# A token-matching attention and expert layer: one matmul for four mask blocks, and matmuls that nobody reads

## The edit

The mask is computed for four blocks at once. `units`, `sides` and `others` are laid out on 32 partitions (MU = 4 slots x 8 units): partition p belongs to slot p // 8 and unit p mod 8. `others` has a part for each of four slots, filled only on that slot's partitions, so that one bf16 matmul of 512 columns writes the mask of four blocks into a whole bank; it opens the accumulation, and the energies are added to it. The flags and `sides` (now 2 x 128 elements on 32 partitions) are worked out by DVE later, behind a wait for the new semaphore `s_mask`. POOL builds the new constants behind `s_consts`, with another sequence of operations; PE and DVE wait for `s_order`, raised earlier, ahead of the rank step, and for `s_consts` ahead of the chunk loop. A new helper `run_idle(k)` issues k fp16 matmuls of 512 columns into bank `mm[3]` that nobody reads. It is called with 17 and, behind a wait for `s_moved`, with 10 ahead of the first transposes; with 11 behind the projection; and with 8 behind the router's logits.

```diff
+MS = 4
+MU = MS * CG
...
-        iota_q8 = sb("iota_q8", [CG, CG])
-        units = sb("units", [CG, HEADS, GT], BF16)
-        others = sb("others", [CG, HEADS, GT], BF16)
-        sides = sb("sides", [CG, CG, HEADS, GT], BF16)
-        nbq = sb("nbq", [CG, CG], BF16)
+        iota_q8 = sb("iota_q8", [MU, 2])
+        slot_of = sb("slot_of", [MU, 4])
+        unit_of = sb("unit_of", [MU, HEADS, GT], BF16)
+        units = sb("units", [MU, HEADS, GT], BF16)
+        others = sb("others", [MU, MS, P], BF16)
+        sides = sb("sides", [MU, 2, P], BF16)
+        nbq = sb("nbq", [MU, 2], BF16)
+        q8r = sb("q8r", [MU, 1])
...
 # POOL
             pool.drain()
+            pool.drain().then_inc(s_order, 1)
...
-            pool.affine_select(out=units[:, :, :], in_=units[:, :, :], compare_op=ALU.is_ge, fill=0.0, base=0,
-                               pattern=[[0, HEADS], [1, GT]], channel_multiplier=-UNIT)
-            pool.drain()
-            pool.affine_select(out=units[:, :, :], in_=units[:, :, :], compare_op=ALU.is_ge, fill=0.0, base=UNIT - 1,
-                               pattern=[[0, HEADS], [-1, GT]], channel_multiplier=UNIT)
-            pool.drain()
-            pool.tensor_tensor(sides[:, 0, :, :], others[:, :, :], units[:, :, :], ALU.mult)
-            pool.drain()
-            pool.tensor_tensor(others[:, :, :], others[:, :, :], sides[:, 0, :, :], ALU.subtract)
             pool.drain().then_inc(s_consts, 1)
+            iota(iota_q8[:, :], [[MU, 2]], 0, 1)
+            iota(slot_of[:, 0:1], [[0, 1]], 0, 1)
+            iota(unit_of[:, :, :], [[0, HEADS], [1, GT // UNIT], [0, UNIT]], 0, 0)
+            iota(others[:, :, :], [[1, MS], [0, P]], 0, 0)
+            pool.memset(slot_of[:, 1:2], 0.0)
+            pool.drain()
+            for k in range(1, MS):
+                pool.tensor_scalar(slot_of[:, 2:3], slot_of[:, 0:1], float(CG * k), None, ALU.is_ge)
+                pool.drain()
+                pool.tensor_tensor(slot_of[:, 1:2], slot_of[:, 1:2], slot_of[:, 2:3], ALU.add)
+                pool.drain()
+            pool.tensor_scalar(slot_of[:, 2:3], slot_of[:, 1:2], -float(CG), None, ALU.mult)
+            pool.drain()
+            pool.tensor_tensor(slot_of[:, 3:4], slot_of[:, 0:1], slot_of[:, 2:3], ALU.add)
+            pool.drain()
+            pool.tensor_scalar(units[:, :, :], unit_of[:, :, :], slot_of[:, 3:4], None, ALU.is_equal)
+            pool.tensor_scalar(others[:, :, :], others[:, :, :], slot_of[:, 1:2], -1e30, ALU.is_equal, ALU.mult)
+            pool.drain()
+            pool.tensor_scalar(unit_of[:, :, :], units[:, :, :], -1.0, 1.0, ALU.mult, ALU.add)
+            pool.drain()
+            pool.tensor_tensor(others[:, :, :], others[:, :, :],
+                               unit_of[:, :, :].rearrange("p (o j) k -> p o (j k)", o=1).to_broadcast([MU, MS, P]), ALU.mult)
+            pool.drain().then_inc(s_mask, 1)
...
 # PE
-            pe.wait_ge(s_consts, 1)
+            pe.wait_ge(s_order, 1)
...
+            def run_idle(k):
+                for i in range(k):
+                    pe.matmul(mm[3][:, :], ones_h[:, :], pay[:, :, :].rearrange("p t k -> p (t k)")[:, 0:512], start=True, stop=True)
...
+                run_idle(17)
+                pe.wait_ge(s_moved, c * 16 + 16)
+                run_idle(10)
                 pe.wait_ge(s_xn, c + 1)
                 turn_rows(xn, ps_x, ps_x2).then_inc(s_xt_mm, 1)
...
                 for half in range(2):
+                    pe.matmul(ps_s[half][:, :], sides[:, half, :], others[:, :, :].rearrange("p s n -> p (s n)"), start=True, stop=False,
+                              skip_group_check=True)
                     for g in range(4 * half, 4 * half + 4):
                         o_ = ps_s[half][:, P * (g % 4):P * (g % 4 + 1)]
                         for h in range(2):
-                            pe.matmul(o_, qt[:, h, g, :, :].rearrange("p j r -> p (j r)"),
-                                      kt[:, h, g, :, :].rearrange("p j r -> p (j r)"), start=h == 0, stop=False)
-                        last = pe.matmul(o_, sides[:, g, :, :].rearrange("p j k -> p (j k)"),
-                                         others[:, :, :].rearrange("p j k -> p (j k)"), start=False, stop=True)
+                            last = pe.matmul(o_, qt[:, h, g, :, :].rearrange("p j r -> p (j r)"),
+                                             kt[:, h, g, :, :].rearrange("p j r -> p (j r)"), start=False, stop=h == 1, skip_group_check=True)
                     last.then_inc(s_s_mm, 1)
...
                 last.then_inc(s_y_mm, 1)
+                run_idle(11)
                 pe.wait_ge(s_xf, c + 1)
                 turn_rows(xf, ps_x, ps_x2).then_inc(s_xft_mm, 1)
...
                 pe.matmul(ps_l, xft[0:DH, 1, :], wsw_s[0:DH, 1, :], start=False, stop=True).then_inc(s_l_mm, 1)
+                run_idle(8)
                 pe.wait_ge(s_bx, c + 1)
...
 # DVE
-            dve.wait_ge(s_consts, 1)
+            dve.wait_ge(s_order, 1)
...
+            dve.wait_ge(s_consts, 1)
             with dve.Fori(0, n) as c:
...
-                dve.tensor_scalar(nbq[:, :], iota_q8[:, :], ab[0:CG, 2 * TG:2 * TG + 1], None, ALU.is_lt)
+                dve.tensor_copy(q8r[:, :], ab[0:MU, 2 * TG:2 * TG + 1])
...
-                dve.tensor_tensor(sides[:, :, :, :].rearrange("p q j k -> p q (j k)"),
-                                  units[:, :, :].rearrange("p (o j) k -> p o (j k)", o=1).to_broadcast([CG, CG, P]),
-                                  nbq[:, :].rearrange("p (q o) -> p q o", o=1).to_broadcast([CG, CG, P]), ALU.mult).then_inc(s_sides, 1)
+                dve.wait_ge(s_mask, 1)
+                then(dve.tensor_scalar(nbq[:, :], iota_q8[:, :], q8r[:, :], None, ALU.is_lt))
+                dve.tensor_tensor(sides[:, :, :], units[:, :, :].rearrange("p (o j) k -> p o (j k)", o=1).to_broadcast([MU, 2, P]),
+                                  nbq[:, :].rearrange("p (q o) -> p q o", o=1).to_broadcast([MU, 2, P]), ALU.mult).then_inc(s_sides, 1)
```

More of the change, by code:

```diff
@@ L259, in build @@
         s_consts = sem("s_consts")
+        s_order = sem("s_order")
+        s_mask = sem("s_mask")
         s_rows_set = sem("s_rows_set")
@@ L420, in _ @@
             iota(pcol[:, :], [[0, 1]], 0, 1)
-            iota(iota_q8[:, :], [[CG, CG]], 0, 0)
             pool.memset(m16[:, :], 0.0)
@@ L434, in _ @@
             pool.memset(lead_h[:, :], 0.0)
-            pool.memset(units[:, :, :], 1.0)
-            pool.memset(others[:, :, :], -1e30)
             pool.drain()
@@ L447, in _ @@
                                compare_op=ALU.not_equal, fill=1.0, base=0, pattern=[[0, 2], [-UNIT, CU]], channel_multiplier=1)
-            pool.affine_select(out=units[:, :, :], in_=units[:, :, :], compare_op=ALU.is_ge, fill=0.0, base=0,
-                               pattern=[[0, HEADS], [1, GT]], channel_multiplier=-UNIT)
-            pool.drain()
-            pool.affine_select(out=units[:, :, :], in_=units[:, :, :], compare_op=ALU.is_ge, fill=0.0, base=UNIT - 1,
-                               pattern=[[0, HEADS], [-1, GT]], channel_multiplier=UNIT)
+            pool.drain().then_inc(s_consts, 1)
+            iota(iota_q8[:, :], [[MU, 2]], 0, 1)
[3 more added lines that the diff above has]
+            pool.memset(slot_of[:, 1:2], 0.0)
+            pool.drain()
+            for k in range(1, MS):
[4 more added lines that the diff above has]
+            pool.tensor_scalar(slot_of[:, 2:3], slot_of[:, 1:2], -float(CG), None, ALU.mult)
             pool.drain()
-            pool.tensor_tensor(sides[:, 0, :, :], others[:, :, :], units[:, :, :], ALU.mult)
+            pool.tensor_tensor(slot_of[:, 3:4], slot_of[:, 0:1], slot_of[:, 2:3], ALU.add)
             pool.drain()
-            pool.tensor_tensor(others[:, :, :], others[:, :, :], sides[:, 0, :, :], ALU.subtract)
-            pool.drain().then_inc(s_consts, 1)
+            pool.tensor_scalar(units[:, :, :], unit_of[:, :, :], slot_of[:, 3:4], None, ALU.is_equal)
[6 more added lines that the diff above has]
+            pool.drain().then_inc(s_mask, 1)
             def deviation(s, count):
@@ L598, in _ @@
             pe.wait_ge(s_bytes, 1)
+            pe.wait_ge(s_consts, 1)
             pe.wait_ge(s_counts, 1)
```

## What the kernel has to compute

```
h = emb[pred]  (0 where there is no match)                       # 64 x 128 x 192
h = h + attention(layernorm(h))     # 8 heads of 192; the 128 tokens of a row are viewed as 16-token groups
h = h + experts(layernorm(h))       # 8 experts, 192 -> 768 -> 192, top 1, capacity 1280
```

## Where the time went without the edit

| what | value |
|---|---|
| median of 3 timed runs | 162.58 us (162.49 to 162.8) |
| the profiled execution | 159.88 us |
| its span, first to last instruction | 158.1 us |
| mean granted TensorE clock | 0.932 |
| PE busy | 93.2 us (59% of the span) |
| PE weight loads busy | 83.4 us (53%) |
| DVE busy | 66.5 us (42%) |
| ACT, POOL busy | 23.4 us, 25.5 us |

### Profiler output for the unedited kernel

The page is one execution under the profiler, slowest core; times in us unless marked ns, Lnnn a source line. Parts: engine busy times, 40 slices in busy tenths (PEclk is TensorE's granted clock), DMA queues, the critical chain, the costliest instruction groups (busy, mean ns, idle before and its releaser), DMA issues.

```text
span 158.1 us, 1972 instructions
## 1 busy us (share of the span) xinstructions
PE 93.2 (59%) x625; PEld 83.4 (53%) x625; DVE 66.5 (42%) x212; ACT 23.4 (15%) x51; POOL 25.5 (16%) x59
## 2 busy tenths in 40 slices
PE   0000000121059999989069882599999999999400
PEld 0000000020024699967059681499999999999300
DVE  2799998668320011122851103517772234113500
ACT  0600000000001212102222100413111222110400
POOL 6999850003010000000000002000000000000160
PEclk9999999999999999999956999559999999999955
DMA  1999999980399999999000000279999200000252
GB/s 24 292 214 246 209 201 218 217 198 0 53 239 224 222 345 366 326 292 145 13 4 2 2 0 0 74 247 324 318 322 323 66 2 0 4 0 0 65 203 125
DMA packets 20482, 24.21 MB, mean 153 GB/s; under 512 B 960, under 2 KB 18458, under 8 KB 20214
## 3 DMA queue, kind: packets, MB, share of 16 engines
q1 hardware_dynamic: 16260, 17.61, 40.9%
q10 hardware_dynamic: 3844, 5.12, 14.8%
q0 software_dynamic: 368, 1.35, 2.3%
HBM read 15.46 MB, written 9.74 MB: 159 GB/s over the span
## 4 chain that ended last, share of the span: by engine, by line
PE 58%; DVE 23%; issue 5%; DMA 4%; DVEq 3%; POOL 2%; POOLq 1%; SPq 0%
PE bank L706 10%; PE bank L698 7%; PE bank L699 7%; DVE work L795 6%; PE bank L632 4%; PE bank L631 4%; PE bank L675 3%; PE bank L712 3%; PE bank L644 3%; DVE work L798 3%; PE bank L665 3%; PE bank L622 3%; DMA emb_t<-in_L_tok_emb,idi 2%; PE bank L623 2%; DVEq L761 2%
## 5 line engine op out<-in xcount | busy, mean ns | idle before, releaser
L698 PE MATMUL bank<-xft,w_s 97*128 97x128 f32 x96 | 19.9, 291 | 0.0
L699 PE MATMUL bank<-xft,w_s 96*128 96x128 f32 x96 | 19.8, 289 | 0.0
L706 PE MATMUL bank<-w_s,area 128*128 128x192 f32 x96 | 17.2, 329 | 0.0
L574 PE MATMUL bank<-cls,before_h 128*128 128x12 f16 x4 | 0.3, 172 | 28.2 <-DVE cls L819 28.2
L698 PEld LDWEIGHTS bank<-xft,w_s 97*128 97x128 f32 x96 | 16.2, 207 | 0.2 <-issue 0.2
L699 PEld LDWEIGHTS bank<-xft,w_s 96*128 96x128 f32 x96 | 15.7, 205 | 0.0
L706 PEld LDWEIGHTS bank<-w_s,area 128*128 128x128 f32 x96 | 15.5, 190 | 0.2 <-issue 0.2
L574 PEld LDWEIGHTS bank<-cls,before_h 128*128 128x128 f16 x4 | 0.2, 104 | 28.2 <-issue 28.2
L555 ACT ACTIVATE area<-bank 128x384 f32<-128x384 f32 x16 | 7.9, 491 | 30.1 <-PE bank L699 30.1
L631 PE MATMUL bank<-xt,area 97*96 97x128 f32 x64 | 12.2, 271 | 0.0
L632 PE MATMUL bank<-xt,area 96*96 96x128 f32 x64 | 12.2, 271 | 0.0
(11 more groups left out here) (289 smaller groups left out, 149.4 us busy)
## 6 DMA issues: line engine op xcount, KB each, us to landing
out<-zero SPq DMA_DIRECT2D x8, 768.0 KB, 8.6
w_s<-in_L_ffn_w SPq DMA_DIRECT2D x6, 768.0 KB
area<-in_L_attn_W_qkv SPq DMA_DIRECT2D x2, 1728.0 KB
w_s<-in_L_ffn_w ACTq DMA_DIRECT2D x1, 2304.0 KB
w_s<-in_L_ffn_w SPq DMA_DIRECT2D x1, 2304.0 KB
wproj_s<-in_L_attn_W_proj ACTq DMA_DIRECT2D x1, 1152.0 KB, 24.0
v_d<-work ACTq DMA_DIRECT2D x1, 768.0 KB, 7.2
work<-v_d ACTq DMA_DIRECT2D x8, 96.0 KB, 6.3
```

What stands on the lines that cost most here:

```text
L698: pe.matmul(o_, w1_s[:, 0, e, fs], xft[:, 0, :], start=True, stop=False)
L699: last = pe.matmul(o_, w1_s[0:DH, 1, e, fs], xft[0:DH, 1, :], start=False, stop=True)
L706: last = pe.matmul(ps_s[e % 2][:, 0:D], hg[:, e % 2, P * f:P * (f + 1)], w2_s[:, f, e, :], start=f == 0, stop=f == FC - 1)
```

## On the chip

Change in run time: -3.2%.

The changed kernel takes 154.05 us (median of 4 runs, 153.63 to 154.22); the kernel before 162.54 (161.17 to 162.8). The ratio is 0.9675, with a 95% interval of 0.9585 to 0.9764. The profiled execution took 153.63 us with a span of 151.9, where that of before took 159.88 with 158.1: 6.25 less. Executions of the kernel before lie anywhere between 157.9 and 162.9 us, with a mean granted clock of 0.93 to 0.89, and the ratios are taken from the faster ones, so they speak of less than the medians do.

What follows compares the result with a forecast made beforehand. PE held 58% of the chain of waits, its clock at half in some stretches. Terms of -3.0, -0.7, +0.2, -2.65 and +0.1 sum to -6.05, taking the median from 162.58 to 156.5 us; range 153.9 to 159.7.

Steps and rivals of the forecast that it cites:

- the sum as forecast: Whole kernel: all five parts come as priced, giving 155.3 to 157.7 us, likeliest 156.5; chance 0.60.
- transposes later than 45: Sign of a wrong forecast: first transposes start after 45 us instead of 44.4 to 44.5, the queue being too long.
- term 5: New mask constants on POOL: their effect on DVE costs +0.1 us, ends 0 and +0.8.
- Price of an unread matmul: One 512-column fp16 matmul on PE takes 0.44 us at the slow clock, 0.22 at the fast.
- Term 1: First pause: 17 and 10 unread matmuls raise the clock before the value stage, -3.0 us, ends 0 and -3.2.
- Term 2: Energies: two 512-column bf16 matmuls replace eight mask matmuls, -0.7 us, ends -0.4 and -0.8.
- the four alone 0.64: Energies: four records take 0.64 us without their mask matmul, 0.79 with it, so eight masks cost 1.2.
- Term 3: Softmax pause, left unfilled: the clock should fall again, +0.2 us, ends +1.2 and -1.9.
- Term 4: Router pause: 11 and 8 unread matmuls hold the clock for L685, -2.65 us, ends 0 and -2.7.
- rival E: POOL's constants run past 38 us and delay the table gather, each us costing one; 159.5 at 3 us; chance 0.05.
- rival D: Unread matmuls do not raise the clock and delay real work in PE's queue, 167.5 us; chance 0.05.
- Rival A: Softmax pause no longer drops the clock, -1.9 us there, giving 154.4 us; chance 0.12.

## Review

### Why the prediction was right, point by point

The time, 154.05, lies in the range, but only 0.15 us inside its lower end, and below the 155.3 to 157.7 of the sum as forecast. The sum against the profiled execution was right to 0.2 us (-6.05 against -6.25), and that is partly luck: in the order of the table above, the stretches missed their terms by +0.89, +0.02, -1.09, -0.53 and +0.49, which cancel. One of the prediction's own signs of being wrong came, transposes later than 45 (45.45). It was meant for a queue of unread matmuls that is too long; the ten ended 0.41 before the transposes, and the delay is that of term 5.

- *Price of an unread matmul.* Forecast 0.44 and 0.22; measured 0.43 at first, and 0.22 for the last ten. The seventeen took 5.2 us (forecast 4.5 to 5.7 from 36.24 on), and their rate had doubled by 40.2, well before the transposes.
- *Term 1* was right in mechanism and size (-3.0 against -2.98), and taking the 46 away brings a value stage of 8.3 us back.
- *Term 2* is the mis-sized one: -0.7 against -1.79, beyond its end of -0.8. The step that failed is "the four alone 0.64". That time ends at the start of the mask behind them, so it holds the step to the mask as well; the query tiles in the same trace ran at 0.11 a record, which would have given 0.44. The price of a mask in between was 0.36, not 0.15.
- *Term 3* came out at -0.33 for +0.2, inside its ends. Where it was left unfilled, the experiments show it between 9.0 and 10.5 us.
- *Term 4* was right in mechanism; its size is 2.16, because the 5.3 us at half speed held the end of the chunk loop, which hardly became shorter: L685 to the first hidden record took 0.81 us before and 0.76 after, with a wait for no other engine in front of it.
- *Term 5* is the second mis-sized one: +0.99 for +0.1. POOL's chain ended at 30.5, between the forecast's 27 and 38, so rival E did not come; but its two wide operations lay beside DVE operations on the chain, and the first rank matmul came at 28.94, not at 28.2 to 28.4. I had named the mechanism and given it too small an end (+0.8).
- *The median* fell by 8.5, 2.2 more than the profiled executions. I had left the 2.7 us between profile and median of before unexplained. The 0.2% for what a measurement can tell from no change was too small as well: executions of the kernel before spread by some 5 us, those of the changed kernel by 0.6. That the fillings took longer low stretches away from the other executions of before would fit this; no profile of such an execution was taken, so it is not shown. Nor is the clock the whole of it: at a mean clock of 0.93 the executions of before still lie between 157.9 and 159.9 us.
- *Readings that were off.* The sum of rival D leaves out that at 0.44 us the eleven would also have ended some 2.1 us late (94.4 + 4.8 = 99.2, for 97.18). The rise said to come 3.2 us after the attention-value matmuls began is counted from their weight load; from the matmul at 82.49 it is 3.0. Neither moves the forecast.

Rival A did not come of itself, but filling the pause gave about what it was priced at: 9.46 us before became 7.68, 1.8 less, for 1.9.

### What to carry to other kernels

Where durations of one shape double inside a trace, believe them over the clock column, and fill a pause ahead of dense matmuls with unread ones, counted so that they end before the next operand comes: leaving the first pause empty cost 3.1 us of the value stage here, fifteen too many cost 2.7. Group matmuls by the number of rows, or pad the small ones to the rows of their neighbours, before merging them. Put a second engine's wide constant work beside a part of VectorE's program that nothing waits for; moving it to another busy part took away only about two thirds of its cost here.

### What the runs showed of the hardware that I had not expected

- Weights of the next matmul were loaded 0.11 us ahead between 96-row operands of different types, and not ahead at all between 8 and 96 rows, nor between 32 and 96 (in the changed kernel load and matmul of the energies both start at 67.17); the two steps of a group cost 0.25 us (0.80 against 0.55).
- PE was busy 3.89 of 4.00 us around 8-row fp32 masks, and the clock fell all the same; with 8-row masks in bf16 it held through the energies.
- VectorE operations beside POOL's wide mask operations ended with them, within 0.1 us in three cases: 0.17 us became 0.62 and 1.12, 0.23 became 1.09.
- The length of a low stretch was 6.8 or 10.2 us behind pauses of equal length, by execution.
